# Inputs given already transposed, and causal masks added in quarters, in a decoder layer

## The diff under test

The host hands in `x` a second time, as `xt`, and the context, as `ctxt`, both as 16 groups with the 128 features in partitions and the 512 rows of a group along them. For retention, `xT` is loaded from `xt` instead of being made by four transposes of TensorE and a copy of ScalarE; for cross attention, `cT` is loaded from `ctxt` in the same way, and the buffer `cg` goes. The rows of `x` are still loaded for the residual. `x` is still turned on chip in the cross and self stages. In self-attention, each of the two masks of a tile, until now two matmuls of 128 by 128 over 512 columns, becomes four matmuls of 64 by 64 over 512 columns, one for each half of the output's partitions (`b`) and each bank (`r`), where `r` also picks the half of the mask's and the identity's rows.

```diff
-    cg = [sb(f"cg{p}", [P, GT, P]) for p in range(2)]
+    def sp_turned_rows(q):
+        sp.dma_start(xT[q % 2][:, :], xt[q]).then_inc(l_xT.of(q), 16)
+
     sp.dma_start(ident[:, :], const_ident).then_inc(l_ident, 16)
-    sp_rows(0)
+    sp_turned_rows(0)
...
+    sp_turned_rows(1)
-    for q in range(1, FIRST):
+    for q in range(FIRST):
         sp_rows(q)
...
     def sp_load_context(g):
-        sp.wait_ge(*f_cT(g - NG - 2))
-        sp.dma_start(cg[g % 2][:, :, :], group_rows(ctxf, g)).then_inc(l_c.of(g - NG), 16)
+        if g - NG >= 2:
+            sp.wait_ge(*f_V(g - 2))
+        sp.dma_start(cT[g % 2][:, :], ctxt[g - NG]).then_inc(l_c.of(g - NG), 16)
...
+        if k == 0 and 2 <= g + 1 and begun(g + 1) and kind(g + 1) == "ret":
+            sp.wait_ge(*f_V(g - 1))
+            sp_turned_rows(g + 1)
...
+    def pe_mask(first, mask):
+        for b in range(2):
+            for r in range(2):
+                rows_r = slice(64 * r, 64 * r + 64)
+                pe.matmul(bank[64 * b:64 * b + 64, first + r, :], identb[rows_r, rows_r],
+                          mask[rows_r, :].unsqueeze(1).broadcast_to([64, 8, S]), start=True, stop=False)
...
         if causal:
-            for r in range(2):
-                pe.matmul(bank[:, S_BANK + r, :], identb[:, :], mask_s.unsqueeze(1).broadcast_to([P, 8, S]), start=True, stop=False)
+            pe_mask(S_BANK, mask_s)
...
         if causal:
-            for r in range(2):
-                pe.matmul(bank[:, T_BANK + r, :], identb[:, :], mask_t.unsqueeze(1).broadcast_to([P, 8, S]), start=True, stop=False)
+            pe_mask(T_BANK, mask_t)
...
-        if k == 0:
+        if k == 0 and kind(g) != "ret":
             pe.wait_ge(*f_ql(g - 1))
-            if kind(g) == "ret":
-                pe.wait_ge(*l_x(g))
-            else:
-                pe.wait_ge(*f_y(g - NG))
-            pe_turn(bankA, tiles_of(g)).then_inc(f_xT.of(g), 1)
+            pe.wait_ge(*f_y(g - NG))
+            pe_turn(bankA, tiles_of(g)).then_inc(f_xT.of(softmaxed(g)), 1)
         if k == 1:
-            pe.wait_ge(*f_xTs(g))
             if g in (0, NG):
                 pe.wait_ge(*((l_others, 32) if g else (l_first, 16)))
             if kind(g) == "ret":
+                pe.wait_ge(*l_xT(g))
+                pe.wait_ge(*f_ql(g - 1))
                 pe.matmul(bankA, w["G"], xT[g % 2][:, :], start=True, stop=True).then_inc(f_G.of(g), 1)
-            if kind(g) == "cross":
-                pe.wait_ge(*l_c(g - NG))
-                pe_turn(bankA, cg[g % 2]).then_inc(f_cT.of(g - NG), 1)
         if k == 2:
             if kind(g) == "ret":
                 pe.wait_ge(*f_gate(g))
+            else:
+                pe.wait_ge(*f_xTs(softmaxed(g)))
             if kind(g) == "cross":
-                pe.wait_ge(*f_cTs(g - NG))
+                pe.wait_ge(*l_c(g - NG))
...
-        if k == 0:
+        if k == 0 and kd != "ret":
             act.wait_ge(*f_V(g - 2))
             act.wait_ge(*f_Q(g - 2))
-            act.wait_ge(*f_xT(g))
-            act.copy(xT[g % 2][:, :], bankA).then_inc(f_xTs.of(g), 1)
+            act.wait_ge(*f_xT(softmaxed(g)))
+            act.copy(xT[g % 2][:, :], bankA).then_inc(f_xTs.of(softmaxed(g)), 1)
...
-        if k == 1 and kd == "cross":
-            act.wait_ge(*f_cT(g - NG))
-            act.copy(cT[g % 2][:, :], bankA).then_inc(f_cTs.of(g - NG), 1)
...
-            pool.wait_ge(*f_xT(g))
+            pool.wait_ge(*(l_x(g) if kind(g) == "ret" else f_xT(softmaxed(g))))
...
+    def turned(v):
+        return c(v.reshape(-1, GW, P).transpose(0, 2, 1))
```

More of the change, by code:

```diff
@@ L102, in __call__, with build @@
         return self.sems[i % len(self.sems)], max(i // len(self.sems) + 1, 0) * self.inc
-def build(nc, x, ctxt, wmats, cols, rows, const_ident, const_masks, const_ids, const_tri, const_rev, const_steps, const_blocks, const_region, const_pads, const_rows, wg, w1, bb1t, w2, bb2, out):
+def build(nc, x, xt, ctxt, wmats, cols, rows, const_ident, const_masks, const_ids, const_tri, const_rev, const_steps, const_blocks, const_region, const_pads, const_rows, wg, w1, bb1t, w2, bb2, out):
     T_N = x.shape[0] * x.shape[1]
@@ L122, in build @@
     xf = x.rearrange("b s d -> (b s) d")
-    ctxf = ctxt.rearrange("b s d -> (b s) d")
     outf = out.rearrange("b s d -> (b s) d")
@@ L207, in build @@
     l_x = count("l_x", 16, NG)
+    l_xT = count("l_xT", 16, 2)
     l_c = count("l_c", 16, 2)
@@ L213, in build @@
     l_rows = count("l_rows", 2 * GT * 16, 2)
[L215 to L219, removed]
+    f_xT, f_G, f_Q, f_K, f_V, f_mT, f_OT, f_out = (count(f"f_{n}") for n in
+                                                   ("xT", "G", "Q", "K", "V", "mT", "OT", "out"))
+    f_xTs, f_gate, f_qh, f_kh, f_Vh, f_mTs, f_OTs, f_On, f_y, f_Kz = (count(f"f_{n}") for n in (
+        "xTs", "gate", "qh", "kh", "Vh", "mTs", "OTs", "On", "y", "Kz"))
     f_ql, f_kl, f_V32, f_Vl, f_r = (count(f"f_{n}") for n in ("ql", "kl", "V32", "Vl", "r"))
@@ L390, in sp_slot @@
         g, k = s // GT, s % GT
-        if k == 0:
-            if begun(g + 1) and kind(g + 1) == "cross":
-                sp_load_context(g + 1)
+        if k == 0 and begun(g + 1) and kind(g + 1) == "cross":
+            sp_load_context(g + 1)
+        if k == 0 and 2 <= g + 1 and begun(g + 1) and kind(g + 1) == "ret":
+            sp.wait_ge(*f_V(g - 1))
+            sp_turned_rows(g + 1)
         if k == 1 and begun(g - 2) and kind(g - 2) != "ret":
@@ L1290, in lay_out @@
     c = np.ascontiguousarray
-    return {"x": a["x"], "ctxt": a["ctx_1024"], "wmats": c(wmats), "cols": c(cols), "rows": c(rows),
+    def turned(v):
+        return c(v.reshape(-1, GW, P).transpose(0, 2, 1))
+    return {"x": a["x"], "xt": turned(a["x"]), "ctxt": turned(a["ctx_1024"]), "wmats": c(wmats), "cols": c(cols), "rows": c(rows),
             "const_ident": ident, "const_masks": masks, **routing_constants(a["x"].shape[0] * S // P), "wg": N("wg"),
```

## The computation

```python
# retention, 16 heads of 8
scores = einsum('bhst,..', Q, K) / sqrt(8)
retained = (scores * decay_mask) @ V
x = layernorm(x + (norm(retained) * sigmoid(x @ Wg + bg)) @ Wo + bo)
# cross attention: q from x, k and v from the context
x = layernorm(x + softmax(q @ k.T / sqrt(8)) @ v @ Wo + bo)
# causal self-attention, then layernorm (g1, b1)
scores = where(causal, scores, finfo.min)
h = layernorm(x + softmax(scores) @ v @ w_o, g1, b1)
# top 2 of 8 experts: gelu(h @ w1 + bb1) @ w2 + bb2, weighted
out = layernorm(h + moe, g2, b2)
```

## The kernel as it stood

| what | value |
|---|---|
| time before, median of 3 runs | 1396.26 us (1394.37 to 1396.39) |
| the profiled execution: its own time | 1391.74 us |
| its span in the profile | 1390.4 us |
| TensorE (PE) busy, matmuls | 1128.4 us, 81% of the span |
| VectorE (DVE) busy | 925.8 us, 67% |
| ScalarE (ACT) busy | 805.2 us, 58% |
| GpSimd (POOL) busy | 929.4 us, 67% |
| mean granted TensorE clock | 0.878 |
| the chain that ended last | PE 42%, POOL 21%, issue 18%, ACT 8% |

### One profiled run, no edit

One profiled execution on the slowest core, in us unless ns is written; L12 is line 12 of the kernel. 1 busy time (PEld: TensorE's weight loads), 2 busy tenths in 40 slices (PEclk: granted clock), 3 DMA queues, 4 the chain that ended last, 5 costly groups with the idle time before them and its releaser, 6 DMA issues.

```text
span 1390.4 us, 45718 instructions
## 1 busy us (share of the span) xinstructions
PE 1128.4 (81%) x17570; PEld 770.8 (55%) x17570; DVE 925.8 (67%) x2479; ACT 805.2 (58%) x1768; POOL 929.4 (67%) x881
## 2 busy tenths in 40 slices
PE   5888888888989999999998988873199999998330
PEld 2454555554555555555555555453099999998100
DVE  3677677776667767767877777644256666655785
ACT  2233333367889888888766665431066666665255
POOL 3677777776666666555667676786557767666698
PEclk9989887898999999999999999865599999999555
DMA  4344221222223222222121212101122233322353
GB/s 115 87 133 119 87 57 51 60 61 64 57 80 86 82 82 73 71 65 60 45 69 47 69 48 62 56 29 35 52 75 82 82 86 82 90 76 61 117 154 96
DMA packets 136020, 104.40 MB, mean 75 GB/s; under 512 B 19307, under 2 KB 130412, under 8 KB 135772
## 3 DMA queue, kind: packets, MB, share of 16 engines
q1 hardware_dynamic: 127388, 84.10, 22.0%
q0 software_dynamic: 8416, 17.38, 3.9%
HBM read 37.38 MB, written 26.75 MB: 46 GB/s over the span
## 4 chain that ended last, share of the span: by engine, by line
PE 42%; POOL 21%; issue 18%; ACT 8%; DMA 4%; DVE 3%; SPq 1%; DVEq 1%; another core or an unknown queue 1%; POOLq 0%; ACTq 0%
POOL Plo L728 7%; PE bank L1072 6%; PE bank L1081 6%; PE bank L413 5%; ACT Kz L650 5%; DMA xrow<-block_rows 3%; PE bank L481 3%; PE bank L511 3%; POOL rstd L737 2%; PE bank L428 2%; POOL block_rows L746 2%; PE bank L424 2%; POOL mrs L1224 2%; PE bank L446 2%; PE bank L474 2%
## 5 line engine op out<-in xcount | busy, mean ns | idle before, releaser
L728 POOL TENSOR_TENSOR Plo<-P 128x1024 f16<-128x1024 f32 x192 | 363.4, 1893 | 260.5 <-ACT P L689 185.9
L1122 POOL DMA_INDIRECT expert_rows<-yo,ix x135 | 187.7, 1391 | 98.0 <-DVE ix L1116 60.8
L1095 ACT ACTIVATE G<-bank,we 128x128 f32<-128x128 f32 x540 | 154.1, 368 | 80.3 <-PE bank L1072 77.2
L474 PE MATMUL bank<-Vh,P 64*128 64x17 f16 (+1 forms) x3072 | 150.7, 170 | 34.7 <-POOL Plo L728 23.6
L778 DVE TENSOR_REDUCE mx<-bank 128x16 f16<-128x1024 f32 x128 | 156.8, 1225 | 31.7 <-PE bank L428 25.3
L474 PEld LDWEIGHTS bank<-Vh,P 64*128 64x128 bf16 x3072 | 126.1, 94 | 79.9 <-POOL Plo L728 41.0
L650 ACT ACTIVATE Kz<-kh,col 128x512 f16<-128x512 f16 x256 | 163.2, 714 | 0.1
L689 ACT ACTIVATE P<-bank 128x1024 f32<-128x1024 f32 x128 | 131.4, 1026 | 51.5 <-PE bank L451 43.0
L475 PE MATMUL bank<-Vh,Plo 64*128 64x17 f16 (+1 forms) x3072 | 148.3, 168 | 13.2 <-issue 13.1
L476 PE MATMUL bank<-Vl,P 64*128 64x16 f16 x3072 | 148.8, 167 | 9.6 <-issue 9.6
L746 POOL DMA_INDIRECT block_rows<-xs,slots x128 | 126.9, 991 | 37.1 <-issue 35.8
(11 more groups left out here) (161 smaller groups left out, 2304.8 us busy)
## 6 DMA issues: line engine op xcount, KB each, us to landing
Qz<-qh SPq DMA_DIRECT2D x192, 64.0 KB
Kst<-kh SPq DMA_DIRECT2D x192, 64.0 KB
xrow<-block_rows SPq DMA_DIRECT2D x135, 65.0 KB
y_t<-expert_rows SPq DMA_DIRECT2D x16, 512.0 KB, 4.1
Qz<-ql SPq DMA_DIRECT2D x96, 64.0 KB
Kst<-kl SPq DMA_DIRECT2D x96, 64.0 KB
xs<-x SPq DMA_DIRECT2D x16, 256.0 KB, 3.3
cg<-ctxt SPq DMA_DIRECT2D x16, 256.0 KB, 3.2
```

The source lines that it names most:

```text
L474: pe.matmul(o, up[rows_b, cs], Vh[g % 3][rows_b, t, c, 0:nv], start=True, stop=False)
L728: pool.tensor_tensor(Plo[n % 2][:, :], P32[n % 2][:, :], upper(n), ALU.subtract).then_inc(f_Pl.of(n), 1)
L1095: i = act.activation(G[b][:, c, :], bank[:, 2 + p, c * P:(c + 1) * P], ACT.Gelu_apprx_tanh, bias=we[b][:, B1 + c:B1 + c + 1])
L1122: pool.indirect_dma_start(ydst[:, :], bass.IndirectOffsetOnAxis(ix2[s % 4][:, :], 0), yo[s % 4][:, :], None).then_inc(b_sc.of(s), 16)
```

## On the chip

Run time went down by 1.6%.

The changed kernel took 1371.68 us (median of 4 runs, 1367.65 to 1378.09) where the kernel before took 1396.2: a ratio of 0.9844, 95% interval 0.9811 to 0.9877, or 22 us by the ratio (17 to 26) and 24.5 us by the medians. The profiled execution took 1367.65 us, 24 us less than that of before.

A forecast was written before the change was run, and what follows sets the result against it. TensorE was taken to hold the pace, though not alone. Turns (19 us) and masks (11.5 to 27.5) made 30 to 47 us; three quarters of the middle, 29 us, gave 1367 us, 8 times in 10 between 1350 and 1387.

The forecast's parts named there:

- TensorE's turns of x in retention: Retention: one turn of four tiles leaves TensorE in each of 16 groups, 0.59 us of the chain each.
- its turns of the context in cross attention: Cross attention: one turn leaves TensorE in each of 16 groups, 0.59 us each; with retention's, 32 turns are 19 us.
- the masks of self-attention: Self-attention: 128 masks as quarters that stream at once give back 0.09 to 0.215 us each, 11.5 to 27.5 us.
- three quarters: Whole sum: not all of TensorE's 30 to 47 us is on the path; three quarters of the middle counts, 29 us.
- the loss of clock: Attention, 600 us: less work lowers TensorE's granted clock some 0.05, costing 30 us, about 1402 us; slower 0.08.
- the hop to ScalarE and back: Retention: a hop from TensorE to ScalarE and back goes with each turn; no size given.

## Review

### Why the time fell inside the range though two of three terms were off

The forecast was 1367 us, 29 us faster: 9 us for TensorE's turns of x in retention, 9 for its turns of the context in cross attention and 11.5 to 27.5 for the masks of self-attention, and of the sum three quarters; measured were 1371.7 us, with a ratio of 0.9844 (0.9811 to 0.9877). The main cause of the gain is that work went from where it held the pace: the way through ScalarE at the start, TensorE's turns in cross attention, and half of its mask streaming in the first 16 tiles of self-attention. The loads of transposed inputs alone made the kernel 13 us faster (9 to 18; ratio 0.9905), the quartered masks alone 6 (2 to 9; ratio 0.9958). Two of the forecast's three terms were too large and a gain that it did not count filled part of the gap, so that it came within 5 us is partly luck.

**Retention: counted, and not paid.** The forecast counted 16 turns of 0.59 us in retention, 9 us, as TensorE's, and noted only in passing that TensorE idles 14 of 100 us there. In the trace the 64 tiles of retention took 282.2 us after and 284.1 before. The other kernels with the loads and without dead work took 284.3 to 287.1, and the one with the masks alone, which still turns x, 286.8, so even the 2 us are within the scatter. With 15 of the 16 turns put back as dead work they took 280.0, the least of all. Between 100 and 300 us, where turns of an estimated 6.5 us had gone (11 groups of 0.59 us), TensorE was busy 169.7 us before and 169.0 after, and its clock fell from 0.86 to 0.83; with the dead turns it was busy 165.4 us at 0.90. Removed work came back as a lower clock and left the time as it was. TensorE does not hold the pace there: it waits for GpSimd's subtraction (12.5 us of those 200 before, 13.3 after), and the chain of waits before, followed back from 240 to 180 us, has no matmul among its lines:

```profile
by line: issue 39.4%; POOL Plo L728 31.9%; POOL rstd L737 11.7%; POOL OT L756 6.1%; POOL xs L753 5.7%; POOL ve L734 5.2%; POOL mv L735 2.6%; POOL nmr L739 1.6%; POOLq L727 0.3%; POOLq L733 0.1%
```

The chain puts 39% to nothing; ahead of that subtraction the profile names VectorE (46.0 us between 100 and 300 us), and which of the two sets the pace was not tested. The step that failed is reading "busy 86%" as "holds the pace". The forecast had the loss of clock (30 us) only as the way to a slower kernel, and did not charge it to this term.

**The start: not counted, and paid.** The first subtraction on GpSimd started 5.1 us earlier (32.5 against 37.6; 31.0 to 32.3 in the other kernels with the loads). The load of x, the turn (1.10 us), a table load (1.28), the copy (0.59) and the gate matmul stood in a row, and the gate matmuls of the next two groups waited 1.3 us each for their copies as well. In the kernel with the masks alone, which still turns x, the start stayed at 37.6. With dead turns ahead of the second and third gate matmul and no copies it was 31.8: what was paid for there is the hop to ScalarE and back, which the forecast named for retention without a price, and not TensorE's turn.

**Cross attention: counted, and paid in the main.** Forecast 9 us for 16 turns; the 64 tiles took 255.7 us after, against 266.5. Single executions scatter here: the other kernels with the loads took 257.7 to 260.7, and the one with the masks alone, which turns the context as before, 261.6, so by the means the gain is 5.5 us. With dead turns put back and ScalarE's copies left out the stage took 266.4. TensorE's idle time in it stayed at 25 us in all three (25.0 before, 25.5 after, 24.9 with dead turns), and its busy time went from 241.5 to 230.3 and back to 241.5. So TensorE's turns are what was paid for, though ScalarE is busy 87 of 100 us there.

**The masks: right in the price of one, wrong in the place.** As quarters a mask is four matmuls of 64 by 64 that can run at once. The forecast gave a quartered mask 0.09 to 0.215 us less and multiplied by all 128. In the chain the mask and the scores behind it shrank from 0.77 to 0.56 us at the full clock, 0.21 us. The Trainium skill, "TensorEngine Tiling (Array Packing)", section "Tiling Modes", says that the tiles of a split array work independently and can run matmuls in parallel. This trace agrees: four quarters and the four score products behind them took 0.56 us in the chain together, where eight full-width passes of 0.215 us would take 1.7.

But 128 times 0.21 us, 27 us, became 7. In tiles 128 to 144 TensorE was busy 69.36 of 69.9 us at the full clock, and each tile became 0.34 us shorter, 5.4 us in all; every kernel with quarters took 64.3 to 64.5 us there, unless a dead matmul was put into each tile as well (70.3), and every one with full masks 69.9 to 70.0. The two stretches, before and after:

```profile
588.20:658.10 69.90, 69.36 (x1310) 39.87 (x1309) 51.16 (x110) 57.95 (x94) 37.05 (x32) 1.00 0.24 64
```

```profile
570.40:634.80 64.40, 61.21 (x1371) 37.50 (x1370) 48.77 (x109) 56.47 (x94) 37.55 (x32) 1.00 0.25 69
```

From tile 144 on, where the routing of the experts joins in, a tile took 5.9 us instead of 4.4, and the next 32 tiles took 187.3 us before and 187.6 after. There the granted clock fell from 0.94 to 0.86. TensorE's groups in that stretch, before (busy us, mean ns):

```profile
L424 PE MATMUL bank<-masks_b,identb 128*128 128x512 bf16 x64 | 21.5, 420 | 0.0
L446 PE MATMUL bank<-masks_b,identb 128*128 128x512 bf16 x64 | 19.5, 387 | 0.0
...
L511 PE MATMUL bank<-xT,W 128*128 128x512 f32 x16 | 12.6, 880 | 0.6 <-DVE lg L872 0.6
L481 PE MATMUL bank<-ident,xs 128*128 128x128 f32 x64 | 10.5, 287 | 0.0
...
L589 PE MATMUL bank<-W,xT 128*128 128x128 f32 x64 | 9.3, 288 | 0.0
```

and after:

```profile
L426 PE MATMUL bank<-masks_b,identb 64*64 64x512 bf16 x256 | 30.7, 470 | 0.0
...
L520 PE MATMUL bank<-xT,W 128*128 128x512 f32 x16 | 15.4, 1062 | 1.4 <-DVE lg L878 1.4
...
L493 PE MATMUL bank<-ident,xs 128*128 128x128 f32 x64 | 13.7, 350 | 0.0
L598 PE MATMUL bank<-W,xT 128*128 128x128 f32 x64 | 11.8, 341 | 0.3 <-DVE xs L853 0.3
```

The masks are busy 10.3 us less, but the K projections, the turns and the V projections, which the change left alone, 8.5 us more, and TensorE as a whole only 2.1 less (167.27 against 169.33); its idle time grew by 2.3 us (18.1 to 20.3). So in the accounts most of the masks' gain went into slower matmuls, the rest into waits. The Trainium skill, "TensorE: Matmul & The Clock Gate", Part 1, says that the throttled state is the default and that TensorE's activity releases it; in this stretch the clock follows TensorE's load in the same sense: 0.94 before, 0.86 with the quarters, 0.93 with a dead matmul added to each tile.

Whether the lower clock caused the loss or only came with it is not settled. With most of GpSimd's subtraction left out the same 32 tiles took 159.1 us with quarters and 156.8 with full masks: 28 and 31 us less, so the loop from the scores through exponential and subtraction to the sums, or GpSimd's queue, holds a good part of the pace there; yet the quarters were no faster with it short, the clock again lower (0.95 against 1.00). With a dead matmul of 0.63 us put ahead of each tile's sums, the clock came back to 0.93 (between 650 and 850 us it had been 0.85) and these 32 tiles took 190.2 us, 2.6 more for 20 us of work. What the runs show is that 13 us less (64 masks at 0.21 us) or 20 us more of TensorE's work moved this stretch by 0 to 3 us, with the clock falling where work was taken and rising where it was added. The term of the forecast that was mis-sized is the number of masks paid for: 32 of 128 gave most of their price, the other 96 nearly nothing.

**The sum.** 5 us ahead of the first tile, 2 in retention, 11 in cross attention and 7 in self-attention are the 25 us by which the last tile's subtraction came earlier. The retention and mask terms were too large, and the start, not in it, made up for part: 25 us in this trace, 22 by the ratio of the runs.

### What to carry to other kernels

Ask of each stage whether the engine is full there (busy nearly all of the stretch, at the full clock) before a removed instruction is counted at its price: here a stretch at 99% gave back 80% of it (0.34 of 0.42 us a tile). Below that the busy share does not tell: cross attention at 91% gave back much of what was removed, the later tiles of self-attention at 90% and retention at 85% nearly nothing. What told them apart was the engine's idle time after the removal, the same 25 us in cross attention, but longer in the other two; dead work put back shows it stage by stage. Where TensorE has idle time, taking work from it may lower its clock, and the matmuls that stay take longer. Ahead of a pipeline's first tile count the hops between engines: here they were worth 5 us, and two of the three turns, put back without them, next to nothing.

### What the runs showed of the hardware

- The granted clock fell although TensorE was busy most of the time: 0.86 in a stretch with 167 of 188 us busy, in part after sums of narrow matmuls with idle spells of 0.35 to 0.53 us between them. Such spells alone do not tell when: in the kernel before, spells of 0.37 and 0.51 us (704 to 706 us) were followed by matmuls at the full clock. In that stretch the mask and its scores took 0.56 us in the chain at the full clock and 1.00 at the lower level.
- More work took less busy time: between 100 and 300 us of retention TensorE was busy 165.4 us with dead turns, at 0.90, and 169.0 without, at 0.83.
